# Token attention and routed experts in one kernel: engine loops written out, the experts' work dealt over the attention steps from the 52nd on

## The edit

Every engine's part of the middle stage is written out for 512 steps, with constants where registers were; there is no engine loop in it any more. The expert units stand in one row for all 39 tiles, 17 a tile (the two `x` units become one that fills 256 columns of one bank, taken by one DVE copy): x of the first tile, then for each tile h0, h1 y0, h2 y1, ... h7 y6, x of the next tile, y7. These 663 units are dealt evenly over steps 52 to 511 in that order, 257 steps with one unit and 203 with two, no step with none. The bodies of the units, the attention's products and ACT's instructions stay as they were. SP's and POOL's instructions are sorted by step: the first tile load stands behind the stack of head 4, and each later one where its buffer comes free.

```diff
-        PAIRS = NB * H // 2
-        STEPS = 2 * TB
-        FIRST = PAIRS - SLOT_TILES // 3
+        HEADS = NB * H
+        LAST = HEADS * TB
+        START = 52
+        SLOTS = 3
...
         def expert_plan():
-            steps = [[] for _ in range(STEPS)]
-            for tt in range(3):
...
+            units = expert_units()
+            steps = [[] for _ in range(LAST)]
+            for k, u in enumerate(units):
+                steps[START + k * (LAST - START) // len(units)].append(u)
+            return steps
...
+        def expert_units():
+            units = [("x", 0, 0)]
+            for n in range(SLOT_TILES):
+                for f in range(FC + 2):
+                    if f < FC:
+                        units.append(("h", n, f))
+                    elif f == FC and n + 1 < SLOT_TILES:
+                        units.append(("x", n + 1, 0))
+                    if 1 <= f <= FC:
+                        units.append(("y", n, f - 1))
+            return [u for u in units if u[0] != "y" or u[2] < FC]
...
 SP
-                with sp.Fori(FIRST, PAIRS - 1) as i:
-                    ahead(i)
+                plan = expert_plan()
+                freed = [0] * SLOTS + [step_of(plan, ("y", n, FC - 1)) + 1 for n in range(SLOT_TILES - SLOTS)]
+                head, n = 2, 0
+                for g in range(LAST):
+                    if g == TB * (head - 1) and head < HEADS:
+                        load_stack(head)
+                        head += 1
+                    if g == START - 4:
+                        sp.wait_ge(routed, 1)
+                        sp.wait_ge(b1_stored, 16)
+                        sp.wait_ge(scattered, 16 * TILES)
+                    while n < SLOT_TILES and freed[n] <= g and g >= START - 4:
+                        load_tile(n)
+                        n += 1
...
 DVE
-                                    nc.vector.tensor_copy(xsT[:, a, b], ps[:, bank(k), 0:P]).then_inc(ring_taken, 1)
+                        nc.vector.tensor_copy(xsT[:, n % SLOTS].rearrange("p c t -> p (c t)"), ps[:, bank(use[u]), 0:KC * P]
+                                              ).then_inc(ring_taken, 1)
...
 PE
-                        if b == 0:
-                            pe.wait_ge(tile_loaded[a], 16 * TILE_DMAS * (i - FIRST + 1))
-                        for at in range(0, P, CW):
-                            last = nc.tensor.matmul(ps[at:at + CW, bank(k), 0:P], xs[:, a, b * P + at:b * P + at + CW],
-                                                    ident[:, :], start=True, stop=True, tile_position=(0, at))
+                        pe.wait_ge(tile_loaded[slot], 16 * TILE_DMAS * (n // SLOTS + 1))
+                        for c in range(KC):
+                            for at in range(0, P, CW):
+                                last = nc.tensor.matmul(ps[at:at + CW, bank(k), c * P:(c + 1) * P],
+                                                        xs[:, slot, c * P + at:c * P + at + CW],
+                                                        ident[:, :], start=True, stop=True, tile_position=(0, at))
...
-                plain_body(0, route=True)
-                with pe.Fori(1, FIRST) as i:
-                    plain_body(i)
-                expert_body(FIRST)
-                with pe.Fori(FIRST + 1, PAIRS - 1) as i:
-                    expert_body(i)
-                expert_body(PAIRS - 1, True)
+                for g in range(LAST):
+                    if g + 1 < LAST:
+                        logits(g + 1)
...
+                    for u in plan[g]:
+                        expert(u, use)
+                    values(g)
```

More of the change, by code:

```diff
@@ L752, in build, with use_numbers, step_of @@
         scattered = sem("scattered")
-        def ring_base(i):
-            return 30 * (i - FIRST)
-        def expert_plan():
-            steps = [[] for _ in range(STEPS)]
-            for tt in range(3):
[L762 to L776, removed]
+        def expert_units():
[9 more added lines that the diff above has]
+            return [u for u in units if u[0] != "y" or u[2] < FC]
+        def expert_plan():
+            units = expert_units()
[3 more added lines that the diff above has]
+            return steps
+        def use_numbers():
+            uses = [u for u in expert_units() if u[0] != "y"]
+            return {u: k for k, u in enumerate(uses)}
+        def step_of(plan, unit):
+            return [g for g in range(LAST) if unit in plan[g]][0]
         def bank(k):
@@ L917, in _ @@
                     if t == TILES // 2:
-                        copy_v(1, 0)
-                        store_o(0, 0)
+                        copy_v(2)
+                        store_o(0)
                     nc.gpsimd.indirect_dma_start(x_slots, bass.IndirectOffsetOnAxis(ap=pos_u[:, t:t + 1], axis=0),
                                                  XN[:, t], None).then_inc(scattered, 16)
[L922 to L937, removed]
+                copy_v(3)
+                store_o(1)
+                plan = expert_plan()
+                for g in range(2 * TB, LAST):
+                    if g % TB == 0:
+                        head = g // TB - 1
+                        if head > 1:
+                            if head + 2 < HEADS:
+                                copy_v(head + 2)
+                            store_o(head)
+                    for kind, n, f in plan[g - 1]:
+                        if kind == "y" and f == FC - 1:
+                            store_y(n)
             @block.scalar
@@ L941, in _ @@
                 head_scale = act.alloc_register("head_scale")
[L943 to L963, removed]
                 act.wait_ge(scales_made, 1)
@@ L966, in _ @@
                     act.wait_ge(xn_kept[par], 32 * GROUPS // 2)
-                body(0, route=True)
-                with act.Fori(1, PAIRS) as i:
-                    body(i)
+                for g in range(LAST):
+                    if g == 2:
+                        act.wait_ge(logits_shifted, 1)
+                        nc.scalar.activation(ex, lg, ACT.Exp).then_inc(logits_exp, 1)
+                    if g == 3:
+                        act.wait_ge(b1_turned, 1)
+                        nc.scalar.copy(wvcT[:, :, :], ps[:, RING + 1].rearrange("p (a b) -> p a b", a=KC))
+                        nc.scalar.copy(b1T, ps[:, RING, 0:NE * FC]).then_inc(b1_copied, 1)
+                    if g % TB == 0:
+                        act.reg_load(head_scale, tau_bits[0:1, g // TB:g // TB + 1])
+                    for half in range(2):
+                        act.wait_ge(logits_ready, 2 * g + half + 1)
+                        if half == 0:
+                            at_least(act, av_done, g - DEEP + 1)
+                        nc.scalar.activation(probs[:, g % DEEP, half * 1024:(half + 1) * 1024],
+                                             ps[:, 2 * half:2 * half + 2].rearrange("p a b -> p (a b)"),
+                                             ACT.Exp, scale=head_scale
+                                             ).then_inc(probs_ready, 1)
             @block.vector
@@ L973, in _ @@
                 nc.vector.memset(ps[:, AV], 0.0).then_inc(o_cleared, 1)
[L975 to L1002, removed]
-                                    nc.vector.tensor_copy(xsT[:, a, b], ps[:, bank(k), 0:P]).then_inc(ring_taken, 1)
-                                else:
-                                    nc.vector.tensor_scalar(hT[:, b], ps[:, bank(k), 0:P], b1s[:, a, b:b + 1], 0.0,
-                                                            ALU.add, ALU.max).then_inc(ring_taken, 1)
-                        if s == 0:
-                            norm_o(i - 1, 1)
-                        if s == TB:
-                            norm_o(i, 0)
@@ L1077, in _, with logits @@
                 mark(nc.vector.tensor_reduce(diag[:, :], ident[:, :].rearrange("p (a b) -> p b a", b=CD), AX.X, ALU.add))
-                plain_body(0)
-                with dve.Fori(1, FIRST) as i:
-                    plain_body(i)
-                expert_body(FIRST)
-                with dve.Fori(FIRST + 1, PAIRS) as i:
-                    expert_body(i)
+                plan, use = expert_plan(), use_numbers()
+                for g in range(LAST):
+                    if g % TB == 0 and g > 0:
+                        turn_o(g // TB - 1)
+                    for u in plan[g]:
+                        take_unit(u, use)
+                    if g % TB == 0 and g > 0:
+                        norm_o(g // TB - 1)
             @block.tensor
             def _(pe):
-                def logits(i, s):
-                    hh, m = s // TB, s % TB
-                    g = STEPS * i + s
+                def logits(g):
+                    hh, m = g // TB % 2, g % TB
                     if m == 0:
-                        pe.wait_ge(stack_loaded[hh], 16 * STACK_DMAS * (i + 1))
+                        pe.wait_ge(stack_loaded[hh], 16 * STACK_DMAS * (g // (2 * TB) + 1))
                     for half in range(2):
```

(34 more changed lines are left out.)

152 lines of the change are left out of this document (63 added, 89 removed).

## The program it belongs to

```python
xn = layernorm(x)
x  = x + attn(xn) + ffn(xn)

def attn(x):                        # token part, then channel part
    x = x + token_diffusion(layernorm(x)*w+b, Wqk_t, Wv_t, Wo_t, tau_t) * gamma1
    x = x + channel_diffusion(layernorm(x)*w+b, Wqk_c, Wv_c, Wo_c, tau_c) * gamma2
    return x
# token_diffusion, for each of 2 x 16 heads of 16 columns, over 2048 tokens:
#   logits[n,m] = (2 qk[n].qk[m] - |qk[n]|^2 - |qk[m]|^2) / 4 * tau
#   out = softmax(logits) @ v
def ffn(x):                         # one expert of 8 for each token
    gates = onehot(argmax(softmax(x @ router_W + router_b))) * probs
    h = relu(x @ W1[e] + b1[e])     # 256 -> 1024
    y = h @ W2[e] + b2[e]           # 1024 -> 256
    return sum over e of gates[e] * y[e]
```

## Where the time went without the edit

| | |
|---|---|
| median of 3 runs | 1465.22 us (1460.63 to 1468.2) |
| profiled execution, its own time | 1461.25 us |
| its span, first to last instruction | 1459.6 us |
| PE busy | 1388.1 us (95%), 15203 matmul records |
| ACT busy | 1069.9 us (73%); 985.8 us of it the 1024 instructions of L960 |
| DVE, POOL busy | 393.9 us (27%), 220.5 us (15%) |
| mean granted PE clock | 0.987 |
| DMA | 197.29 MB, 135 GB/s; 137 packets of instructions, 2.24 MB |

### Profiler output for the unedited kernel

How to read it: one execution, slowest core, us unless ns; L and a number is a source line. 1 busy time by engine, 2 the same in 40 slices (tenths; PEclk the granted TensorE clock), 3 DMA queues, 4 the chain that set the end, 5 groups by cost and what they waited for, 6 DMA issues and landing times. The chain is left out here.

```text
span 1459.6 us, 39303 instructions
## 1 busy us (share of the span) xinstructions
PE 1388.1 (95%) x15203; PEld 629.4 (43%) x15203; DVE 393.9 (27%) x1009; ACT 1069.9 (73%) x1183; POOL 220.5 (15%) x310
## 2 busy tenths in 40 slices
PE   7999999999999999999999999999999999999978
PEld 5662222234434444344343444343443444444867
DVE  5764000012121111111111112111111211213977
ACT  5568999988787877777777877777777778785122
POOL 2111710000010100000100100101001001001860
PEclk9999999999999999999999999999999999999989
DMA  5679525526454445363544544452644545542423
GB/s 170 245 232 245 151 50 117 153 43 171 108 157 126 109 149 131 94 162 102 145 139 108 162 122 107 146 132 79 173 108 113 170 108 143 138 157 92 148 87 116
DMA packets 125631, 197.29 MB, mean 135 GB/s; under 512 B 22344, under 2 KB 91848, under 8 KB 122024
## 3 DMA queue, kind: packets, MB, share of 16 engines
q1 hardware_dynamic: 116440, 177.22, 43.6%
q0 software_dynamic: 9040, 17.71, 4.4%
HBM read 154.63 MB, written 35.95 MB: 131 GB/s over the span
## 5 line engine op out<-in xcount | busy, mean ns | idle before, releaser
L960 ACT ACTIVATE shared<-ps 128x1024 f32<-128x1024 f32 x1024 | 985.8, 1021 | 244.4 <-PE ps L1099 242.5
L1114 PE MATMUL ps<-shared,work 128*17 128x512 f32 x4096 | 540.7, 599 | 0.0
L1099 PE MATMUL ps<-mov,stat 52*128 52x512 f32 x2048 | 421.6, 467 | 39.7 <-issue 23.0
L1099 PEld LDWEIGHTS ps<-mov,stat 52*128 52x128 f32 x2048 | 168.2, 185 | 532.6 <-ACT shared L960 490.3
L1005 DVE TENSOR_SCALAR work<-ps,work 128x128 f32<-128x128 f32 x312 | 109.4, 351 | 627.3 <-PE ps L1170 627.3
L1151 PE MATMUL ps<-XNW,work 128*32 128x256 f32 x2496 | 199.7, 391 | 0.0
L1170 PE MATMUL ps<-work,XNW 128*32 128x128 f32 x4992 | 195.8, 274 | 0.8 <-issue 0.8
L1170 PEld LDWEIGHTS ps<-work,XNW 128*32 128x32 f32 x4992 | 145.9, 110 | 62.3 <-issue 15.5
L798 POOL DMA_DIRECT2D y_slots<-work x39 | 21.9, 563 | 664.3 <-DVE work L997 604.5
L1114 PEld LDWEIGHTS ps<-shared,work 128*17 128x17 f32 x4096 | 105.9, 98 | 37.8 <-issue 30.0
L1151 PEld LDWEIGHTS ps<-XNW,work 128*32 128x32 f32 x2496 | 49.3, 108 | 110.3 <-issue 109.6
(11 more groups left out here) (168 smaller groups left out, 684.7 us busy)
## 6 DMA issues: line engine op xcount, KB each, us to landing
XNW<-in_L_ffn_W_dram SPq DMA_DIRECT2D x78, 1024.0 KB, 7.0
stat<-q_parts SPq DMA_DIRECT2D x192, 128.0 KB
mov<-q_parts SPq DMA_DIRECT2D x192, 64.0 KB
xg<-in_L_attn_x_dram SPq DMA_DIRECT2D x16, 512.0 KB, 5.0
q_parts<-XNW SPq DMA_DIRECT2D x16, 512.0 KB, 5.3
x_slots<-work SPq DMA_DIRECT2D x1, 4992.0 KB, 16.4
early<-x_slots SPq DMA_DIRECT2D x39, 128.0 KB, 2.1
early<-in_L_ffn_b_dram SPq DMA_DIRECT2D x39, 128.0 KB, 8.4
```

What stands on the lines that cost most here:

```text
L960: nc.scalar.activation(probs[:, s % DEEP, half * 1024:(half + 1) * 1024], ps[:, 2 * half:2 * half + 2].rearrange("p a b -> p (a b)"), ACT. ...
L1099: last = nc.tensor.matmul(ps[:, 2 * half + r], stat[rows, hh, m * P:(m + 1) * P], mov[rows, hh, half * 512:(half + 1) * 512], start=True, ...
L1114: last = nc.tensor.matmul(ps[32 * j:32 * j + VW, AV], Vh[:, hh, m], probs[:, s % DEEP, j * 512:(j + 1) * 512], start=(m == 0), stop=(m == ...
```

## Expected

PE was taken to bound the expert pairs, ACT the rest. Middle stage -28.2 plus first tile 10.8 gave -17.4 us: 1443.8 from the profiled execution, forecast 1446 halfway to the median's base, range 1433 to 1456 (chance 0.62).

## Measured

Change in run time: -1.7%.

The changed kernel takes 1438.57 us (median of 8 runs, 1435.1 to 1440.45) against 1462.38 us for the kernel before (8 runs, 1457.02 to 1468.2): a ratio of 0.9833, with a 95% interval of 0.9813 to 0.9853. The profiled execution takes 1435.85 us against 1461.25, 25.4 less; the forecast was 17.4 less. The median lies 7.4 us under the 1446 that was forecast.

A forecast was written before the change was run, and what follows sets the result against it.

The forecast's parts named there:

- Loops: Middle stage: ten returns of PE's loop over pairs 4 to 14 cost 28.8 us, which writing out removes.
- Dealing: Steps 52 to 511: dealing units evenly gives 1095.4 us against 1095.0 in the old order without loops, so nothing.
- The first tile: Step 52: PE waits 8.5 us for the tile, 0.6 for DVE, loses 1.7 to lower clock; together 10.8 us.
- The sum: Whole kernel: -28.2 for the middle stage plus 10.8 for the first tile gives -17.4 us, last stage unchanged.
- the 0.20: Logits after a one-unit step: their second half waits for ACT, so a two-unit step takes 0.20 us more.
- A: Steps 52 to 511: PE alone counts and the light-step penalty is not paid, time 1399 us; chance 0.09, half of it 0.07.
- B: PE beside SP's 27 stacks: long program fetched too late, stops of 1.08 us cost 29.2, time 1473; chance 0.10.
- C: No difference: eight to fifteen fetch stops, a first tile twice as late, or waits belonging to the place; 1455 to 1466; chance 0.12.

The follow-up runs named there:

- The blocks: The changed kernel with the same units over the same steps, but 257 one-unit steps first, then 203 two-unit steps: 1421.50 us, ratio 0.9729 to the kernel before.
- the early load: The changed kernel with the first three tile loads let in at step 40, ahead of head 4's stack: 1426.39 us, ratio 0.9766 to the kernel before.
- the kernel with the old places: The kernel before with all loops written out and the single x unit, expert units in their former steps: 1423.70 us, ratio 0.9741.

## Afterwards

### Why the prediction was right, point by point

- **Loops, 28.8 us.** Shown: 29.2 us in the stretch with PE's loop alone written out, and none of the ten waits left. That the other loops cost nothing was a little off: with the single x they make 2.6 us, and the single x alone showed no gain.
- **Dealing, nothing.** The reading of one row, the 0.87 us of logits after a lone h, carried over to all 203 heavy steps. Without step 52's extra 10.84 the stretch is 1092.9 us where the sum had 1095.4; it was 2.5 too high, less than a hundredth of a us a step. The same units in their old places make 1091.8, so dealing cost 1.1 where 0.4 was reckoned. The blocks show from the other side that the price sits at the change from light to heavy.
- **The first tile, 10.8 us.** It took 10.84 more than a plain two-unit step, but that the two agree so closely is in part luck. The wait was 8.25 for 8.5 reckoned. The rest of the step came to 1.23 for 0.6, as the same step without the wait (the early load's 3.76) shows against 2.53: its logits still take 1.13 us (212.88 to 214.01), because ACT sets the pace up to there, which the sum left out. The lower clock is what remains, 13.37 - 3.76 - 8.25 = 1.36 for 1.7.
- **The sum, -17.4.** The stretch gave -19.8. The profiled executions differ by 25.4 and the medians by 23.8, and here the working was short: 5.7 us of the 25.4 lie in stages that it called unchanged. Their work is, their clock isn't: it was 0.66 in 15 us of the last stage before and 1.00 after. That the medians owe their 4 us beyond the stretch to the same cause is likely, not shown. The sum took the first execution's last stage for a fixed 122.9; in nine executions it is 119.1 to 124.7.
- **Why the 0.20.** The explanation by ACT alone was too simple. The wait is there (0.25 us before the second half's weights at 706.57), but with a unit in its place the halves took as long as before and PE lost 0.31 at the changes of kind. The price per step was right, the cure drawn from it wrong.
- **The rivals.** A (1399) fell with the steps of 2.73. B fell as well: no wait named issue stands in PE's stretch, with 27 stacks and 39 tiles loaded beside it. One such stop, of 1.04 us at 140.34, stands before the stretch in the kernel with the old places, so such stops occur, but it is one and not 27. C fell with the first tile, which came 12.2 us after the stack and not twice the 12.3, and with the waits, which went with PE's loop while the place stayed. That B cost nothing agrees with the Trainium skill (Runtime: NRT & Kernel Launch, Instruction fetch mechanics), by which straight code is fetched ahead and a taken branch out of what is held is what stalls. The trace before has 23.0 us of waits for the ten taken branches of PE's long loop.

### What to carry to other kernels

When two engines hand a buffer back and forth, cost a step together with the one before it: here the same step costs some 0.20 us more behind a light one than behind a heavy one (2.74 against 2.53 with two units, 2.29 against 2.10 with one; in a row of light steps, every second), so work that is spread evenly can cost more than the same work in blocks. Look at what an engine loop's return costs on the engine that sets the pace before rearranging what is in it; it was the whole gain here, though only for PE's long loop; the branches of the short one and of ACT's cost next to nothing. And when work is moved to an earlier step, move its loads with it: half a head in SP's row was worth 10 us.

### What the runs showed of the hardware that was not expected

Splitting a group of logits products with another kind of product cost PE 0.31 us a step: 0.43 and 0.43 for the halves instead of 0.67 for both, and 0.58 instead of 0.46 for the unit between them. The return of PE's long loop took 3.45 us in its sequencer, that of a short loop of the same engine at most 0.22. And stages whose products are the same in all these kernels took 119.1 to 124.7 us (the last) and 208.98 to 213.21 us (up to step 52), with the granted clock between 0.96 and 1.00 in them; differences of a few us between two profiles of such kernels say nothing unless they lie in the stretch that was edited.
